# Gate weights of a mixture of experts: spread over partitions by DMA instead of by matmul, and applied by GpSimd instead of VectorE

### Which function is being tuned?

```python
scores = softmax(xf @ gw + gb)                      # T x 32
# top 4 of 8 groups of 4 experts (by the sum of the group's best two), then top 4 experts
cw = zeros((T, 32)).at[arange(T)[:, None], indices].add(weights)     # gate weights
def body(y, p):                                      # one expert
    w1e, b1e, w3e, b3e, w2e, b2e, we = p
    h = silu(xf @ w1e + b1e) * (xf @ w3e + b3e)
    return (y + we[:, None] * (h @ w2e + b2e), None)
y, _ = scan(body, zeros_like(xf), (w1, b1, w3, b3, w2, b2, cw.T))
z = silu(xf @ sw1 + sb1) * (xf @ sw3 + sb3) @ sw2 + sb2
x = x + layernorm(y + z)
```

### Which lines change?

The matmul that spreads the gate weights is gone. After the transpose, ScalarE copies the float32 weights to SBUF, a DMA stores them in DRAM, and DMAs load them back, each expert's row to 64 partitions, in five pieces of 1, 3, 4, 4 and 4 blocks per half (`CHUNKS`), into the first half of the `probsT` buffer. GpSimd multiplies silu by these weights (`weight_silu`), except in the last block, where VectorE does. The two PSUM banks that held spread weights join the buffers of the blocks (`NA13` from 4 to 6; half 1 uses one fewer than `NA13`). The transpose of half 0's weights comes at step 1 of the last value mix instead of step 7; the transposed norm, logits, maximum and exponential of half 1 come one block later, its gate steps on VectorE are regrouped (`GATE_ALSO`), and its transpose comes at block 15 instead of 17. The inverse deviations of half 1 and of the outputs (`rstd`) are put between GpSimd's weightings. The setup of the selection matrix (`eye32`, `bc_sel`) and the split copy of the weights (`cwT_hl`) are left out.

```diff
@@ -62,6 +62,7 @@
 LAG = 4
 ROUNDS = HG * NT
 MIX = (16, 8, 16, 8)
+LAST = HALVES * NB - 1
 BURST = 4
 LAG_Y = 4
 
...
@@ -71,17 +72,18 @@
           sums=37, spread=40, attn_out=44, attn=45, project=47, norms=48, normedT=54, normedT_out=54, low=55,
           logits=56, logit_max=57, gate_exp=58, gate=59)
 
-BY = dict(spread=4, weightsT0=7, divide=1, project=2, norms=2, rstd1=3, rstd2=5, normedT=8, normedT_out=8, low=8,
-          logits=9, logit_max=8, gate_exp=9, gate=9, weightsT=17,
+BY = dict(spread=4, weightsT0=1, divide=1, project=2, norms=2, rstd1=3, rstd2=5, normedT=9, normedT_out=9, low=9,
+          logits=10, logit_max=9, gate_exp=10, gate=10, weightsT=15,
           output=20, rstd3=22, centre=4, norm_second=7)
 NORM_STEPS = {2: 4, 3: 2, 4: 2, 5: 2}
-GATE_ALSO = {9: 3, 10: 2, 11: 1, 12: 1, 13: 1, 14: 2}
+GATE_ALSO = {10: 3, 11: 2, 12: 2, 13: 2}
 GATE_STEPS = {t: 1 for t in range(59, TILES + LAG)}
 EARLY = 1
 ALSO_ACT = (47, 49, 59)
 PIECES = 6
 WARM = (3, 5, 1, 1, 2, 5)
-NA13 = 4
+NA13 = 6
+CHUNKS = (0, 1, 4, 8, 12, 16)
 CW_SCALE = 4096.0
 BIAS_SCALE = 2048.0
 ABSENT, GONE = -1.0, -2.0
...
@@ -216,10 +215,11 @@
 
         keys_full = act1[:, 0:2, :].rearrange("p a n -> p (a n)")
         q_split = act1[:, 2:4, :].rearrange("p a n -> p (a n)").bitcast(F16).rearrange("p (k n) -> p k n", k=2)
-        k_split = h_sb[:, :, :].rearrange("p a n -> p (a n)").bitcast(F16) \
+        k_split = h_sb[:, 0:4, :].rearrange("p a n -> p (a n)").bitcast(F16) \
             .rearrange("p (s k n) -> p s k n", s=2, k=2)
 
 
+        cw_spread = probsT[:, 0, :, :].rearrange("p a b -> p (a b)").rearrange("p (k n) -> p k n", n=HN)
         scratch = probsT[:, 1, :, :].rearrange("p a b -> p (a b)")
         w_nat = scratch[:, 0:512].rearrange("p (n e) -> p n e", n=4)
         bias_rows = scratch[0:NA, 512:512 + P]
...
@@ -236,7 +236,7 @@
         Q_B, QS_B, QA_B, K_B, KS_B, REST_B = S[2], S[0], [S[0], S[2]], T[1], [T[0], S[1], O, Y], S[3]
         ROWS_B, REL_B, WARM_B = [O, O, Y, Y], S[1], [T[0]] * 4 + [S[2]] * 2
         XT_B = [S[3], Y]
-        A13, C, CW, YE = [S[1], S[2], S[0], O], [T[0], S[3]], [S[3], Y], [T[1], O]
+        A13, CW, YE = [S[1], S[2], S[0], T[0], S[3], O], [S[3], Y], [T[1], O]
         CW_HI, CW_ROWS = 2 * EXPERTS, 3 * EXPERTS
 
         s_x = sem("x_loaded")
...
@@ -341,18 +339,23 @@
         s_out = sem("out_ready")
         s_stored = sem("out_stored")
 
-        N_MASK = 18
+        N_MASK = 17
         N_TABLES = 9
         block = ctx.enter_context(nc.Block())
 
         x_v = x.rearrange("b (t p) d -> p (b t) d", p=P)
         line_store = nc.dram_tensor("embedding_lines_dram", [2, 2, DK, 2, LINE], F16, kind="Internal").ap()
         split_store = nc.dram_tensor("splits_dram", [2, P, 2, SEQ], F16, kind="Internal").ap()
+        cw_store = nc.dram_tensor("gate_weights_dram", [HALVES, 2, BLOCKS, HN], F32, kind="Internal").ap()
         out_v = out.rearrange("b (t p) d -> p (b t) d", p=P)
 
-        def spread_blocks(m):
+        def weighted(m):
 
             return m - m // NB
+
+        def chunk_of(k):
+
+            return max(q for q in range(len(CHUNKS) - 1) if CHUNKS[q] < k)
 
         def block_of(m):
 
...
@@ -441,6 +444,21 @@
             sp.wait_ge(s_w13, 1)
             load_w13(sw3, w3, s_w3)
             for n in range(HALVES):
+                sp.wait_ge(s_cwb, n + 1)
+                sp.dma_start(cw_store[n, :, :, :].rearrange("e k n -> k e n"),
+                             cwT[CW_HI:CW_ROWS, half(n)]).then_inc(s_cws, 16)
+                sp.wait_ge(s_cws, 16 * (n + 1))
+                if n == 0:
+                    sp.wait_ge(s_pv, HALVES + 1)
+                for q, (first, end) in enumerate(zip(CHUNKS, CHUNKS[1:])):
+                    if n:
+                        sp.wait_ge(s_cwl[q], 32 * n)
+                    for e in range(2):
+                        src = bass.AP(cw_store.tensor, ((n * 2 + e) * BLOCKS + first) * HN,
+                                      [[0, INTER], [1, (end - first) * HN]])
+                        sp.dma_start(cw_spread[e * INTER:(e + 1) * INTER, n * BLOCKS + first:n * BLOCKS + end, :]
+                                     .rearrange("p k n -> p (k n)"), src).then_inc(s_cwl[q], 16)
+            for n in range(HALVES):
                 sp.wait_ge(s_out, n + 1)
                 sp.dma_start(out_v[:, blocks(n), :], y_tok[:, blocks(n), :]).then_inc(s_stored, 16)
             sp.wait_ge(s_stored, 16 * HALVES)
...
@@ -583,10 +597,25 @@
             for n in (1, 2):
                 rstd(n, blocks(0), 1)
             reciprocals_by_query(1)
-            for n in (1, 2):
-                rstd(n, blocks(1), 2)
-            for n in range(HALVES):
-                rstd(3, blocks(n), n + 1)
+
+            def weight_silu(m):
+
+                n, k = block_of(m)
+                at = act1[:, buffer(m), :]
+                pool.wait_ge(s_silu, m + 1)
+                pool.wait_ge(s_cwl[chunk_of(k)], 32 * (n + 1))
+                pool.tensor_tensor(out=at, in0=at, in1=cw_spread[:, n * BLOCKS + k - 1, :], op=ALU.mult) \
+                    .then_inc(s_g, 1)
+
+            for m in range(HALVES * NB):
+                if block_of(m)[1] and m != LAST:
+                    weight_silu(m)
+                for n in (1, 2):
+                    if m == BY[f"rstd{n}"]:
+                        rstd(n, blocks(1), 2)
+                if m == BY["rstd3"]:
+                    rstd(3, blocks(0), 1)
+            rstd(3, blocks(1), 2)
 
         @block.vector
         def _(dve):
...
@@ -842,22 +869,18 @@
                                                   ALU.is_equal, ALU.mult)
                 last.then_inc(s_cw, 1)
 
-            def weightsT(n):
-                dve.wait_ge(s_cwh, n + 1)
-                at = slice(EXPERTS, CW_HI)
-                V.scalar_tensor_tensor(cwT_hl[at, half(n)], CW[n][at, 0:HN], CW_SCALE, cwT_hl[at, half(n)], ALU.mult,
-                                       ALU.subtract).then_inc(s_cwt, 1)
-
             def hidden(m):
 
                 k, a, last = block_of(m)[1], buffer(m), last_in(m)
-                dve.wait_ge(s_silu, m + 1)
-                if k:
-                    n = spread_blocks(m)
-                    dve.wait_ge(s_c, n)
-                    V.scalar_tensor_tensor(act1[:, a, :], C[n % 2][:, 0:HN], 1.0 / CW_SCALE, act1[:, a, :], ALU.mult,
-                                           ALU.mult).then_inc(s_g, 1)
-                    dve.wait_ge(s_g, n)
+                if k and m != LAST:
+                    dve.wait_ge(s_g, weighted(m))
+                else:
+                    dve.wait_ge(s_silu, m + 1)
+                if m == LAST:
+                    dve.wait_ge(s_cwl[chunk_of(k)], 32 * HALVES)
+                    V.tensor_tensor(act1[:, a, :], act1[:, a, :], cw_spread[:, HALVES * BLOCKS - 1, :],
+                                    ALU.mult).then_inc(s_g, 1)
+                    dve.wait_ge(s_g, weighted(m))
                 if last is not None:
                     dve.wait_ge(s_y, last + 1)
                 bias = sb3_c if k == 0 else b3_c[:, k - 1:k]
...
@@ -919,14 +942,11 @@
             done = output(0)
             second_norms, second_gate = norms(1), gate_weights(1)
             for m in range(HALVES * NB):
-                if m == 0:
-                    weightsT(0)
                 if m == BY["divide"]:
                     divide(1)
                 if m == BY["weightsT"]:
                     for _ in second_gate:
                         pass
-                    weightsT(1)
                 hidden(m)
                 for part, steps in ((second_norms, NORM_STEPS.get(m, 0)), (second_gate, GATE_ALSO.get(m, 0)),
                                     (done, int(m >= BY["output"]))):
...
@@ -1062,8 +1082,6 @@
             def weightsT(n):
 
                 act.wait_ge(s_cwp, n + 1)
-                A.activation(cwT_hl[0:CW_HI, half(n)], CW[n][0:CW_HI, 0:HN], ACT.Copy,
-                             scale=CW_SCALE).then_inc(s_cwh, 1)
                 A.activation(cwT[CW_HI:CW_ROWS, half(n)], CW[n][CW_HI:CW_ROWS, 0:HN], ACT.Copy).then_inc(s_cwb, 1)
 
             def silu(m):
...
@@ -1319,6 +1337,8 @@
                 (n, k), a, last = block_of(m), buffer(m), last_in(m)
                 if m % NB == 0:
                     pe.wait_ge(s_x2, n + 1)
+                if A13[a] is S[3] and last is None:
+                    pe.wait_ge(s_cwb, 1)
                 if A13[a] is O and last is None:
                     pe.wait_ge(s_ao, HALVES)
                 if last is not None:
...
@@ -1331,19 +1351,6 @@
                     last = M(bank, w13_lo[:, w, k, :], x2_hl[:, 0, at], start=False, stop=True)
                 last.then_inc(s_ab, 1)
 
-            def expert_weights(m):
-
-                n, k = block_of(m)
-                if k == 0:
-                    return
-                if k == 1:
-                    pe.wait_ge(s_cwt, n + 1)
-                    pe.wait_ge(s_cwb, n + 1)
-                if spread_blocks(m) > 2:
```

(22 more changed lines are left out.)

### Where does the old version spend its time?

How to read it: one execution, slowest core, us unless ns; L and a number is a source line. 1 busy time by engine, 2 the same in 40 slices (tenths; PEclk the granted TensorE clock), 3 DMA queues, 4 the chain that set the end, 5 groups by cost and what they waited for, 6 DMA issues and landing times.

```text
span 153.6 us, 4545 instructions; the slowest of 8 cores (152.0 to 153.6 us)
## 1 busy us (share of the span) xinstructions
PE 143.5 (93%) x1762; PEld 112.6 (73%) x1762; DVE 116.7 (76%) x316; ACT 98.5 (64%) x246; POOL 63.9 (42%) x88
## 2 busy tenths in 40 slices
PE   5998999999999999999998999899999999999970
PEld 4866366666567878878765776687999799999960
DVE  2777999797975877775899779726997897787663
ACT  3338699777667877855989899715579535343310
POOL 6288479799999995399011000020110000010001
PEclk9999999999999999999999999999999999999996
DMA  3001123004687207600000000000000000001001
GB/s 93 12 16 44 55 83 92 11 0 140 152 173 237 62 4 171 124 0 4 2 4 0 0 4 2 4 4 0 0 4 2 0 0 6 0 0 38 0 0 34
DMA packets 7039, 6.07 MB, mean 40 GB/s; under 512 B 739, under 2 KB 6378, under 8 KB 7018
## 3 DMA queue, kind: packets, MB, share of 16 engines
q1 hardware_dynamic: 6640, 5.64, 14.2%
q10 hardware_dynamic: 378, 0.14, 0.3%
HBM read 5.01 MB, written 0.77 MB: 38 GB/s over the span
## 4 chain that ended last, share of the span: by engine, by line
PE 56%; issue 15%; ACT 12%; DVE 11%; POOL 4%; POOLq 1%; DVEq 0%; ACTq 0%
PE T L1121 10%; PE O L1282 8%; ACT probs L1012 8%; PE S L1255 6%; PE S L1246 5%; DVE neg_max L730 4%; PE T L1359 4%; PE S L1329 3%; PE S L1330 2%; PE S L1331 2%; POOL qp L514 2%; PE T L1137 2%; PE Y L1214 1%; DVE probsT L737 1%; PE Y L1130 1%
## 5 line engine op out<-in xcount | busy, mean ns | idle before, releaser
L730 DVE TENSOR_REDUCE neg_max<-S 128x1 f32<-128x512 f32 x64 | 41.1, 685 | 12.4 <-PE S L1255 11.9
L1012 ACT ACTIVATE probs<-S,neg_max 128x512 f32<-128x512 f32 x64 | 43.5, 691 | 2.8 <-DVE neg_max L730 2.7
L1121 PE MATMUL T<-ident,probs 128*128 128x128 f32 x256 | 33.7, 273 | 0.9 <-ACT probsT L1020 0.6
L1121 PEld LDWEIGHTS T<-ident,probs 128*128 128x128 f32 x256 | 28.6, 141 | 2.2 <-issue 0.9
L1020 ACT ACTIVATE probsT<-T 128x512 f32<-128x512 f32 x35 | 20.8, 600 | 14.0 <-PE T L1121 13.7
L485 POOL TENSOR_TENSOR stats<-stats,mhalf 128x2 f32<-128x2 f32 (+1 forms) x7 | 5.2, 746 | 56.4 <-DVE stats L619 56.4
L1075 ACT ACTIVATE act<-S,late_cols 128x256 f32<-128x256 f32 x30 | 14.2, 474 | 17.0 <-PE S L1331 16.0
L1246 PE MATMUL S<-k_stack,qc 96*32 96x512 f16 (+11 forms) x320 | 20.1, 340 | 1.1 <-ACT k_stack L1003 0.4
L737 DVE COPY probsT<-T 128x512 f32<-128x512 f32 x29 | 19.8, 682 | 1.0 <-PE T L1121 1.0
L1255 PE MATMUL S<-toep,qp 128*128 128x264 f16 (+23 forms) x128 | 18.5, 267 | 0.0
L864 DVE SCALAR_TENSOR_TENSOR h_sb<-S,late_cols,act 128x256 f32<-128x256 f32 x30 | 14.5, 484 | 5.2 <-PE O L1359 3.8
(11 more groups left out here) (214 smaller groups left out, 221.1 us busy)
## 6 DMA issues: line engine op xcount, KB each, us to landing
toep<-embedding_lines_dram SPq DMA_DIRECT2D x2, 192.0 KB
k_stack<-splits_dram SPq DMA_DIRECT2D x3, 128.0 KB, 2.5
q_stack<-splits_dram SPq DMA_DIRECT2D x3, 96.0 KB, 2.1
x_in<-in_L_attn_x SPq DMA_DIRECT2D x1, 256.0 KB, 3.3
splits_dram<-h_sb SPq DMA_DIRECT2D x1, 256.0 KB, 2.1
out_dram<-xn SPq DMA_DIRECT2D x2, 128.0 KB, 1.8
splits_dram<-act SPq DMA_DIRECT2D x1, 192.0 KB, 2.6
w<-in_L_ffn_sw SPq DMA_DIRECT2D x2, 64.0 KB, 3.0
```

The costliest lines, as they stand in the source:

```text
L730: V.tensor_reduce(neg_max[:, t:t + 1], S[t % NS][:, :], AX, ALU.max, negate=True).then_inc(s_m, 1)
L1012: A.activation(probs[:, t % NE, :], S[t % NS][:, :], ACT.Exp, bias=neg_max[:, t:t + 1], accum_out=sums[:, t:t + 1]).then_inc(s_e, 1)
L1121: last = pe.transpose(bank[:, t * P:(t + 1) * P], src[:, t, :], ident[:, :])
```

### How long did it take before?

| what | value |
|---|---|
| time, median of 3 runs (range) | 155.18 us (154.43 to 162.41) |
| the profiled execution: time, span of its slowest core | 155.28 us, 153.6 us |
| spans of the 8 cores | 152.0 to 153.6 us |
| TensorE busy (matmul) | 143.5 us, 93% |
| VectorE, ScalarE, GpSimd busy | 116.7, 98.5, 63.9 us |
| TensorE busy from 120.0 to 149.3 us (expert blocks) | 28.61 of 29.30 us |
| VectorE, ScalarE, GpSimd busy in that stretch | 23.16, 10.99, 0.70 us |
| granted TensorE clock in that stretch | 1.00 |

### Did it help?

Slower: a run takes 4.4% more time than it did.

The kernel after takes 161.74 us (median of 4 runs, 161.21 to 162.34), against 154.97 us (median of 4 runs) for the kernel before on the same chip: 1.044 times the time (95% interval 1.042 to 1.046), 6.8 us slower. In some runs the cores of one die show a lower granted clock and the time is longer; such runs (here one of the four of the kernel before, 162.41 us) are left out of all ratios and, in the experiments, of the medians.

What follows compares the result with a forecast made beforehand. TensorE was taken to bound the expert stage: -3.5 (matmuls) - 0.3 (a silu wait) + 2.5 (wait at half 1's transposes) + 0.2 (tail) = -1.1, near 154.1 us; 153.8 was predicted, range 151.0 to 156.6.

Steps and rivals of the forecast that it cites:

- The saving: 32 matmuls of 0.11 us: Expert stage: the spreading matmul leaves 32 of 34 blocks, 3.5 us, all on TensorE's path.
- GpSimd's weighting at about 0.65 us a block: Expert blocks: 0.65 us for 128x256, estimated from 0.88 us for 128x384, below the new block period of 1.1.
- a store and a load of about 2.5 us each: Gate weights through DRAM: for half 0, needed some 8 us after the early transpose, this should just fit.
- The rival to slower: Replicated loads, 2 MB a half, under 120 GB/s; both halves wait 2 to 3 us; about 158.5 us; slower by over 2%: 0.08.
- The gate chain of half 1: Logits after block 10 to transposes after block 15: path 8.0 us against 5.5 us of blocks; TensorE waits about 2.5 us.
- 0.3 us off because the wait might be partly hidden: TensorE's wait in half 1: possibly partly hidden, so 153.8 us was taken instead of the sum near 154.1.
- 151.4 us for no wait: Transposes of half 1's gate weights: the time if TensorE does not wait there, 151.4 us.
- the tail of 0.2 us: Last block: a longer tail, adding 0.2 us to the sum.

### Why was the prediction wrong?

The forecast was 153.8 us in a range of 151.0 to 156.6; measured were 161.74 us. The main cause is the 64-fold copying by DMA. Spreading the gate weights over 64 partitions for each expert makes 2 MB a half, and these loads take so long that TensorE waits for weighted blocks (the product `hidden`) in both halves. With each row copied to 16 partitions instead of 64, and the rest of the kernel kept, it took 157.29 us, 4.4 us less, and all of TensorE's waits for `hidden` went. What then remains is 2.5 us over the kernel before on the same chip: a wait of 3.1 us for the transposes of half 1's gate weights, one of 0.9 us for the second norm and a granted clock that fell to 0.50 behind the first, less what the change saves.

- **The saving: 32 matmuls of 0.11 us.** Right. The block period fell from 1.21 to 1.10 us. With other data loaded in place of the gate weights, from an input that needs no round trip, the transposes of half 1 two blocks later and VectorE weighting, the kernel took 151.97 us, faster than before by 1.8% (1.2 to 2.4%).
- **GpSimd's weighting at about 0.65 us a block.** Nearly right for its own time (0.73 us, under the period of 1.1), though the 0.88 us that it was scaled from was a mean of two shapes: in the kernel before, 128x384 takes 0.92 us and 128x256 takes 0.67 us. What the step left out is its effect on VectorE: a pair of gate steps that read only SBUF took 1.39 us beside GpSimd and 0.28 us with the weighting moved to VectorE, while hidden, which reads one input from PSUM, stayed at 0.48 us beside it. The Trainium skill, page "GPSIMD Engine Reference", section "1. Specifications", says that GpSimd shares its SBUF interfaces with VectorE, with contention for VectorE instructions that have two SBUF inputs; the trace agrees, 1.39 against 0.28 us. With the round trip out and the transposes two blocks later, moving the weighting to VectorE cut TensorE's waits from 1.5 to 2.7 us to 0.7 us. The median went from 153.24 to 151.97 us, a step that the spread of the runs does not set clear of noise; in the kernel as it is, moving the weighting alone lowered the median by 0.5 us.
- **The step that failed: a store and a load of about 2.5 us each, so that weighted blocks "just fit".** The store was near (1.9 us). The load was sized after a load of 128 KB from another part of the kernel. Here ten loads follow each other, 2 MB in all, at about 240 GB/s with all 16 DMA engines busy, so that a half takes an estimated 8.7 us; SyncE needs about 0.6 us to issue each. The 64 KB loads landed after 4.6 us and the 256 KB loads after 7.6 us (medians). In half 1 GpSimd got the weights of its first block 8.5 us and of its second 11.7 us after the transposes. On the slowest core TensorE waited 2.9 us for `hidden` in half 0 and 1.8 us in half 1. The queue of the loads ahead is not all of it: the first load of a half, of 64 KB, has none ahead of it and still took 4.0 us (half 0) and 3.2 us (half 1) on that core, 2.5 and 2.6 us on another; with a quarter of the copies (16 KB) it took 1.8 and 1.6 us on the slowest core. Why the first load is slow too stays open. The Trainium skill, page "DMA: Bandwidth & Descriptors", section "Anatomy of one DMA — SWDGE (gpsimd) path", gives for a DMA issued by GpSimd a fixed part of about 2.0 us and a part that grows with the bytes. These loads are issued by SyncE; the quarter-size ones land near that (1.8 us for 16 KB, 2.3 us for 64 KB in the median), the full-size ones do not (4.6 us for 64 KB).
- **The rival to slower: both halves wait 2 to 3 us for pieces, 158.5 us.** The prediction had the right mechanism with the wrong condition: it wanted the loads to move at less than 120 GB/s. They ran at twice that, and still came too late: what held the blocks up was when a piece landed, not whether the mean rate covered the consumption.
- **The gate chain of half 1: 8.0 us from the logits to the weights, TensorE waiting about 2.5 us.** The mechanism was right and the size near, in part by luck: 8.5 us and 3.05 us, of which 1.1 us is the slowed pair of gate steps that the sum did not have. The forecast took 0.3 us off because the wait might be partly hidden; it was not, as all eight cores show it at 3.0 to 3.1 us. (Its 151.4 us for no wait also leaves out the tail of 0.2 us; with it the sum is 151.6.) The sum had no term for the second norm's wait of 0.9 us and none for the clock: on the slowest core the granted clock fell from 1.00 to 0.50 (the 1.2 GHz level) behind this wait, and the next three blocks took 5.0 instead of 3.3 us; on one core it stayed at 1.00. What it also lacked is that the two losses of half 1 lie in one chain: with the transposes moved back to block 17 the wait there vanished, but the wait for `hidden` in half 1 grew on every core, on the slowest from 1.8 to 5.2 us, and the kernel took 164.03 us (there the store of half 1 also landed 1.2 us or more later, on every core). Only without the round trip does that move pay: from 156.4 us (one run) to 153.2 us.

### What carries over to other kernels?

A spread that TensorE does on the chip for 0.11 us a block is cheap beside a DMA that writes every copy: count the bytes after replication (here 64 copies, 2 MB for 32 KB of weights), divide by the rate seen when all cores load together (here about 240 GB/s), and ask when the first pieces land, with the whole queue and its issues, not what one load costs alone. A wait of an engine that sits in one chain with a later one is not a loss to be won back by moving it; test the chain's end first. And when elementwise work goes to GpSimd, look for VectorE's instructions that read only SBUF in the same stretch, and price them anew.

### What did the runs show of the hardware?

- VectorE's `scalar_tensor_tensor` on SBUF operands alone took two to five times as long while GpSimd multiplied (1.39 us instead of 0.28 us for two of 128x32; 1.47 instead of 0.62 us for two of 128x128). Each then took 0.70 to 0.73 us, about as long as one GpSimd multiplication (0.73 us). The same instruction with one PSUM operand was not slowed (0.48 us).
- A wait of TensorE of about 3 us could cost more than its length, but did not always. On the slowest core the granted clock was 1.00 during the wait of 3.05 us and 0.50 behind it, for about 3 us; on core 3 of the same execution it stayed at 1.00 behind a wait of 3.1 us. With a quarter of the copies the slowest core's clock was 0.50 from about 124.5 to 131 us, while its wait of 3.1 us ended at 125.5 us: it fell before the wait was over.
- Replicating loads from one row in DRAM ran at 193 to 259 GB/s on each of the 8 cores while all of them did the same (136 to 140 us); on the slowest core it was 241 GB/s from 138 to 142 us, with a DMA share of 1.04.
